# Windowed attention on eight cores: store and load issued between the shuffles, in pieces of 120 and 8 partitions

### What is the reference?

```python
def layer(x):
    g = group_norm(x, 32 groups)                     # mean, variance over the whole image
    xw = windows(roll(g, -4, -4), 8)                 # b, 1024 windows, 64 queries, 192
    xd = max over 2 x 2 positions of xw              # b, 1024 windows, 16 keys, 192
    q, k, v = xw @ Wq + bq, xd @ Wk + bk, xd @ Wv + bv
    a = (q * 32 ** -0.5) @ k.T + relative_bias       # per window and head: 64 x 16
    a = where(shift_mask, -inf, a)
    o = softmax(a) @ v
    return x + roll(unwindow(o @ Wo + bo), 4, 4)
```

### Which lines change?

A store and a load are each cut by partitions into two DMAs, rows 0 to 119 and rows 120 to 127, and the semaphores of the slots count two completions. The shuffles are issued in three pairs, in the order of VALUE_SLOTS instead of KEY_SLOTS: two shuffles, the store, two shuffles, the load, two shuffles. The first two pairs wait for the first of the two VectorE instructions that make folded_v, the last pair for both. Which bytes move where stays as it is.

```diff
--- before.py
+++ after.py
@@ -53,6 +53,8 @@
 SLOTS = 10
 UP = 16.0
 SCALE = HD ** -0.5
+
+PIECES = (slice(0, 120), slice(120, 128))
 BIG = 32768.0
 
 
@@ -207,22 +209,25 @@
             def load(n):
                 k = n % SLOTS
                 if n >= SLOTS:
-                    sp.wait_ge(s_o[k], 16 * (n // SLOTS))
-                sp.dma_start(x_buf[k][:], x[n]).then_inc(s_x[k], 16)
-
-            def spread_values(n):
+                    sp.wait_ge(s_o[k], 16 * len(PIECES) * (n // SLOTS))
+                for rows in PIECES:
+                    sp.dma_start(x_buf[k][rows], x[n, rows]).then_inc(s_x[k], 16)
+
+            def spread_values(n, heads):
 
                 k = n % 3
-                sp.wait_ge(v_fv, 2 * n + 2)
+                sp.wait_ge(v_fv, 2 * n + (1 if heads[0] in VALUE_SLOTS[:4] else 2))
                 if n >= 3:
                     sp.wait_ge(p_av, n - 2)
-                for slot, h in enumerate(KEY_SLOTS):
+                for h in heads:
+                    slot = KEY_SLOTS.index(h)
                     sp.dma_start(vw[k][NK * slot:NK * slot + NK],
                                  folded_v[n % 2][:, VALUE_SLOTS.index(h)]).then_inc(s_vw[k], 16)
 
             def store(n):
                 sp.wait_ge(v_y, n + 1)
-                sp.dma_start(out[n], x_buf[n % SLOTS][:]).then_inc(s_o[n % SLOTS], 16)
+                for rows in PIECES:
+                    sp.dma_start(out[n, rows], x_buf[n % SLOTS][rows]).then_inc(s_o[n % SLOTS], 16)
 
             for i in range(CHUNKS):
                 k = i % STAT_BUFS
@@ -234,14 +239,19 @@
             for n in range(1, AHEAD):
                 load(n)
             for j in range(STEPS + 3):
+
                 if inside(j):
-                    spread_values(j)
+                    spread_values(j, VALUE_SLOTS[0:2])
                 if inside(j - 3):
                     store(j - 3)
+                if inside(j):
+                    spread_values(j, VALUE_SLOTS[2:4])
                 if inside(j + AHEAD):
                     load(j + AHEAD)
+                if inside(j):
+                    spread_values(j, VALUE_SLOTS[4:6])
             for k in range(SLOTS):
-                sp.wait_ge(s_o[k], 16 * len(range(k, STEPS, SLOTS)))
+                sp.wait_ge(s_o[k], 16 * len(PIECES) * len(range(k, STEPS, SLOTS)))
 
         @block.gpsimd
         def _(pool):
@@ -314,7 +324,7 @@
 
             def tokens_a(n):
 
-                pool.wait_ge(s_x[n % SLOTS], 16 * (n // SLOTS + 1))
+                pool.wait_ge(s_x[n % SLOTS], 16 * len(PIECES) * (n // SLOTS + 1))
                 if n >= ZS:
                     pool.wait_ge(p_s, n - ZS + 1)
                 affine(z_a[n % ZS][:], x_buf[n % SLOTS][:, TB:], slice(0, 128), 0).then_inc(g_z, 1)
@@ -451,7 +461,7 @@
 
             def pool_keys(n):
 
-                dve.wait_ge(s_x[n % SLOTS], 16 * (n // SLOTS + 1))
+                dve.wait_ge(s_x[n % SLOTS], 16 * len(PIECES) * (n // SLOTS + 1))
                 if n:
                     dve.wait_ge(v_pool, n)
                 view = x_buf[n % SLOTS][:].rearrange("p (w m n) -> p w m n", m=4, n=NK)
```

### Where does the old version spend its time?

The page is one execution under the profiler, slowest core; times in us unless marked ns, Lnnn a source line. Parts: engine busy times, 40 slices in busy tenths (PEclk is TensorE's granted clock), DMA queues, the critical chain, the costliest instruction groups (busy, mean ns, idle before and its releaser), DMA issues.

```text
span 636.6 us, 24502 instructions; the slowest of 8 cores (626.3 to 636.6 us)
## 1 busy us (share of the span) xinstructions
PE 413.9 (65%) x10156; PEld 345.4 (54%) x10156; DVE 491.3 (77%) x861; ACT 285.8 (45%) x578; POOL 327.9 (52%) x618
## 2 busy tenths in 40 slices
PE   0000000000458998988888999889999988979984
PEld 0000000000246887777776887777787777867864
DVE  2789978778736977878886888796897877968763
ACT  0000000000037675666655766665776656756641
POOL 6000000000287777668575677785876866868510
PEclk9999999999969998999998999998999999999986
DMA  8999999999106899779687799986887887878654
GB/s 263 338 344 345 332 335 347 343 345 334 51 1 151 193 220 221 179 200 212 181 212 183 191 214 221 197 226 180 199 230 206 210 212 200 214 203 193 161 139 137
DMA packets 81874, 141.02 MB, mean 222 GB/s; under 512 B 9570, under 2 KB 58980, under 8 KB 75620
## 3 DMA queue, kind: packets, MB, share of 16 engines
q1 hardware_dynamic: 80640, 138.45, 78.7%
q10 hardware_dynamic: 1124, 1.01, 0.7%
HBM read 76.50 MB, written 25.17 MB: 160 GB/s over the span
## 4 chain that ended last, share of the span: by engine, by line
PE 62%; DMA 18%; DVE 9%; issue 7%; POOL 1%; ACT 1%; SPq 1%; DVEq 0%; POOLq 0%; ACTq 0%
PE ps L592 58%; DMA stat_x<-stat_source 18%; DVE stats L417 5%; PE ps L695 5%; DVE part L421 1%; SPq L231 1%; ACT folded_k L550 0%; DVE x_buf L492 0%; DVE folded_v L450 0%; POOL z_b L300 0%; DVE pl L486 0%; POOL pooled_b L300 0%; POOL z_a L300 0%; ACT kv L543 0%; POOL pooled_a L300 0%
## 5 line engine op out<-in xcount | busy, mean ns | idle before, releaser
L550 ACT ACTIVATE folded_k<-ps 128x1024 f32<-128x1024 f32 (+1 forms) x128 | 96.8, 808 | 119.4 <-PE ps L592 119.4
L417 DVE BATCH_NORM_STATS2 stats<-stat_x 128x6 f32<-128x512 f32 x192 | 117.4, 676 | 34.0 <-DMA stat_x<-stat_source 33.4
L536 ACT ACTIVATE kh_a<-pooled_a 128x128 f16<-128x128 f32 x64 | 19.8, 310 | 190.6 <-POOL pooled_b L300 188.8
L592 PE MATMUL ps<-ph,vw 96*128 96x64 f16 (+1 forms) x2048 | 93.1, 199 | 2.7 <-DVE pl L486 1.7
L592 PEld LDWEIGHTS ps<-ph,vw 96*128 96x128 f16 (+1 forms) x2048 | 77.8, 107 | 26.4 <-issue 24.2
L450 DVE TENSOR_TENSOR folded_v<-ps,folded_v 128x768 f16<-128x768 f32 (+1 forms) x128 | 87.2, 723 | 5.7 <-ACT folded_v L558 5.7
L443 DVE SCALAR_TENSOR_TENSOR kv<-ps,kv 128x384 f16<-128x384 f32 x64 | 35.7, 558 | 68.9 <-ACT kv L543 68.9
L592 PE MATMUL ps<-pl,vw 96*128 96x64 f16 (+1 forms) x1024 | 86.9, 197 | 2.9 <-issue 2.9
L558 ACT ACTIVATE folded_v<-ps 128x768 f16<-128x768 f32 (+1 forms) x128 | 76.3, 648 | 14.3 <-PE ps L592 9.2
L344 POOL TENSOR_TENSOR rstd<-spread,power 128x2 f32<-128x2 f32 x1 | 0.7, 720 | 155.8 <-DVE spread L433 155.8
L592 PE MATMUL ps<-part,same_group 128*128 128x1 f32 x2 | 0.6, 362 | 122.0 <-DVE part L421 122.0
(11 more groups left out here) (103 smaller groups left out, 1070.7 us busy)
## 6 DMA issues: line engine op xcount, KB each, us to landing
stat_x<-stat_source SPq DMA_DIRECT2D x48, 1024.0 KB, 22.0
vw<-folded_v SPq DMA_DIRECT2D x384, 96.0 KB, 3.8
x_buf<-x SPq DMA_DIRECT2D x64, 384.0 KB, 6.2
y<-x_buf SPq DMA_DIRECT2D x64, 384.0 KB, 4.3
wkv<-Wkv ACTq DMA_DIRECT2D x1, 384.0 KB, 12.8
wq<-Wqt ACTq DMA_DIRECT2D x1, 256.0 KB, 16.7
wo<-Wo ACTq DMA_DIRECT2D x1, 192.0 KB, 7.3
out_bias<-out_bias_hl ACTq DMA_DIRECT2D x8, 0.4 KB, 6.3
```

The costliest lines, as they stand in the source:

```text
L417: last = nc.vector.bn_stats(stats[:, i * (CHUNK // BN) + b, :], stat_x[k][:, BN * b:BN * b + BN])
L536: nc.scalar.activation(kh_a[k][:], pooled_a[k][:], ACT.Copy)
L550: last = nc.scalar.activation(to, given, ACT.Copy)
L592: return nc.tensor.matmul(o, left, right, start=start, stop=stop, skip_group_check=True)
```

### How long did it take before?

| | before |
|---|---|
| device time, median of 3 runs (lowest to highest) | 642.59 us (639.5 to 644.0) |
| the profiled execution, its own time | 638.51 us |
| its span, slowest core (8 cores: 626.3 to 636.6) | 636.6 us |
| TensorE busy, 350 to 500 us | 140.29 of 150 us, granted clock 0.99 |
| VectorE, ScalarE, GpSimd busy, same stretch | 125.73, 100.84, 110.61 us |
| DMA engines' mean busy share, same stretch | 0.84, 208 GB/s |
| chain that ended last | PE 62%, DMA 18%, DVE 9%, issue 7% |
| one shuffle, x384 | 96 KB, 3.8 us from issue to landing |
| one load, x64; one store, x64 | 384 KB each; 6.2 and 4.3 us to landing |

### What was expected?

The prediction took TensorE to bound the kernel, busy 140.29 of 150 us, with late instruction packets as its pauses. It summed 642.6 - 11 + 2 to about 634 us, 8 times in 10 between 618 and 653.

### What happened to the run time?

The edit cost 4.3% of the run time.

The changed kernel takes 670.22 us (median of 4 runs, 666.73 to 673.06) against 643.25 us for the kernel before (4 runs beside it): ratio 1.0429, 95% interval 1.0357 to 1.0501. It is 27 us slower. The profiled execution has spans of 647.5 to 670.3 us over the eight cores.

What follows compares the result with a forecast made beforehand.

Steps and rivals of the forecast that it cites:

- late instruction packets: TensorE's idle time, 200 to 600 us: 33.8 us in 31 issue waits, inferred as instruction packets arriving late behind data.
- The gain: TensorE's issue waits: a third of the late packets come in time, 33.8 / 3, taking 11 us off.
- the burst: Store and load, 768 KB, issued back to back at 405.67 and 406.28 us; TensorE stops 1.24 us behind them.
- the price of the two issues: SyncE's queue: two more issues at about 0.5 us use 1.0 of 1.1 us waiting a step; 2 us added in all.
- The other way that the prediction named: SyncE's queue becomes longest, 0.3 us a step over slack, shuffled values late: about 654 us; slower by over 1%, chance 0.22.

### Why was the prediction wrong?

It forecast 634 us, faster by about 1%, with a range of 618 to 653 us; the kernel took 670.22 us, 4.3% slower.

**The main cause.** SyncE's DMA queue became the longest queue of the step. In the kernel before, eight issues kept it occupied for 5.77 us of a step of 6.785 us (mean of eight cores). With store and load cut in two, ten issues occupy it for 6.94 us, more than the old step, so the step had to grow; it grew to 7.202 us, and 64 steps of 0.417 us more are the 27 us. Cutting store and load alone, in the old order, cost 3.1%, 17.0 us (queue occupied for 7.01 of 7.079 us). Adding only two copies of 512 bytes a step to the kernel before, with store and load whole, cost 2.8% (7.15 of 7.202 us), though the DMA engines were busy for less time than before (483 against 501 us). So two more issues are enough for a loss of this size, even if they move next to nothing. The rest is the new order: alone, with whole transfers, it cost 2.0%, 9.6 us. One run keeps this from being the whole account: with the two small issues moved to ScalarE's queue the time stayed where it was (see what stays open).

**What bounds the kernel.** The prediction said that TensorE bounds it and that its pauses are late instruction packets. That was right, and the traces show it more sharply than the rows it used. In the kernel before, on the slowest core, 23 of the 24 pauses over 0.5 us between 200 and 600 us lie exactly a multiple of 256 instructions of TensorE's program apart, the instruction queue moves packets of 16 KB, and each of the 23 pauses ends 1.3 to 1.8 us after such a packet has ended. The Trainium skill, "Runtime: NRT & Kernel Launch", section "Instruction fetch mechanics", says that engines refill their instructions in blocks of 16 KiB, 256 instructions; the trace agrees. It also calls the cost of crossing a block mostly hidden; here these pauses came to 0.467 us of a step of 6.785 us.

**The gain.** The prediction took off 11 us, a third of TensorE's 33.8 us of such pauses between 200 and 600 us, for spreading store and load over the step. The pauses on the slowest core did fall, to 25.9 us, but over the eight cores only from 0.467 to 0.411 us a step, 3.6 us in 64 steps. The new order with whole transfers does not lower them at all (0.526 us). So spreading the burst was not shown to help; where these pauses fell furthest (0.246 us, with pieces of 112 and 16 rows), TensorE was waiting 0.574 us a step elsewhere. Time that an engine stands waiting for a slower queue can't be won twice.

**The step that failed: the price of the two issues.** The prediction set two more issues of about 0.5 us against the 1.1 us a step in which SyncE's queue waited, took what was left as room, and put 2 us on the whole. Cutting store and load alone measured 17.0 us. By the traces the queue's real room was 6.785 - 5.77 = 1.0 us, and the change added 6.94 - 5.77 = 1.17 us: each small piece takes 0.44 us on the slowest core (0.32 us on the even ones), a pause comes with each issue, and the load takes longer to issue in its new place behind two shuffles (median 0.59 against 0.44 us; a whole load took 0.58 us there too, so its 120 rows are not the reason). With 1.0 us of room against about 1.1 us of work, each good to a tenth or two, it can as well be that the queue sets the step. The other way that the prediction named, this queue becoming the longest with late shuffles behind it, is what happened. It was given 654 us, from 0.3 us a step over the slack; in fact the queue came out only 0.16 us over the old step, 10 us in 64 steps, and the kernel lost 27. What neither sum has is that the order of the shuffles costs too (9.6 us alone), that TensorE itself slows, and that the queue still waits now and then (26.4 us in 400 on the slowest core).

**What carried it to TensorE.** Late issues meant that shuffles landed late; ScalarE waited 57.7 us for them before writing folded_v, and TensorE 24.8 us behind that. A third folded_v tile took TensorE's wait for folded_v down to 0.5 us, and the kernel still lost 3.5% against before: TensorE then stood in front of the attend, 0.113 us a step, until the shuffles had landed, and its pauses every 256 instructions grew from 0.411 to 0.583 us. With the queue full, taking away one wait makes another.

**TensorE's own time.** Matmuls and weight loads took 6.277 us a step before and 6.402 us after, 8 us in 64 steps, for the same work. From 350 to 500 us on the slowest core it is 140.29 us for 3,595 matmuls before, 39.0 ns each, and 127.10 us for 3,112 after, 40.8 ns each, with a mean granted clock of 0.99 and 0.94 of the upper level. Over the eight cores between 200 and 600 us the granted clock was 0.979 before and 0.966 after. In all nine kernels that were run this busy time times the granted clock is the same within 1% (6.14 to 6.18 us), so the lower clock goes with the longer busy time, and the step from 0.979 to 0.966 would make about two thirds of the rise. TensorE paused more in every slower kernel; that the pauses lowered the clock is not shown. The prediction counted waits only.

**What stays open.** First, why the order alone costs 2.0% while SyncE's queue has 84 us of waits: ScalarE's waits for shuffles appear (18.4 us), since the last two go out behind store and load, but TensorE stands behind them for only 4.6 us, and busy time and instruction pauses rise as well; no run separates these. Second, with the 8-row pieces issued from ScalarE's queue the kernel was as slow as the change (4.3%), though SyncE's queue was free again, and now TensorE waited 0.679 us a step for instructions. Pieces of 112 and 16 rows there gave 3.5%, with overlapping intervals. So the cut carries a second cost when the queue is free, and whether it comes from the uneven shares or from more transfers is not settled. Third, why single issues stretch: on every core some 50 issues in 400 us took over 1 us, and what all issues took beyond their medians came to 0.90 us a step before, 0.91 after and 1.19 with the two tiny copies. Without it ten issues would occupy the queue for about 6.0 us and fit into the old step.

### What carries over to other kernels?

Before adding an issue to a DMA queue, add up how long the queue is occupied in a step, pauses between issues and stretched issues included, and compare it with the step. Here most issues held the queue for 0.3 to 0.6 us however small their bytes, and a queue occupied for 85% of the step had no room for two more. If the sums come within a tenth of each other, treat the queue as the new limit and expect the loss through the consumers of what is issued last. The Trainium skill, "DMA: Bandwidth & Descriptors", section "Rules for kernel authors", advises one transfer over 128 partitions rather than two to disjoint halves of them; the trace agrees as far as it goes, as all six kernels here that split them, if unevenly, were slower than the one before.

### What did the runs show of the hardware?

- The issue of a 512-byte copy took 0.44 to 0.46 us of SyncE's queue, hardly less than that of a whole 384 KB load (0.44 to 0.53 us) or a store (0.57 to 0.59 us). Some issues stretch to over 1 us, up to 2.2 us in the kernel before, without any wait that the profile shows.
- How long a load takes to issue depended on where it stood: a whole load took 0.44 us (median) right behind the store and 0.58 us behind two shuffles, where one of 120 partitions took 0.59 us. With the pieces in the old order, the one of 120 partitions took 0.87 us on the slowest core.
- Cutting store and load at 120 raised the time that the DMA engines were busy with the same 138.45 MB from 0.787 x 636.6 = 501 us to 0.809 x 670.3 = 542 us; cutting them at 112 gave 520 us.
- TensorE's pauses at every 256th instruction come to 0.47 us of a step of 6.785 us in the kernel before, 30 us in 64 steps. On the slowest core those over 0.5 us end 1.3 to 1.8 us after a 16 KB packet of the instruction queue.
